# Third layer of a four-layer block: router on two column strips, transposes and expert-bias products in one PSUM bank, two input buffers, updates on three engines

**Profile.** The page is one execution under the profiler, slowest core; times in us unless marked ns, Lnnn a source line. Parts: engine busy times, 40 slices in busy tenths (PEclk is TensorE's granted clock), DMA queues, the critical chain, the costliest instruction groups (busy, mean ns, idle before and its releaser), DMA issues.

```text
span 605.6 us, 7770 instructions
## 1 busy us (share of the span) xinstructions
PE 587.4 (97%) x3005; PEld 468.1 (77%) x3005; DVE 250.1 (41%) x513; ACT 133.1 (22%) x226; POOL 177.0 (29%) x134
## 2 busy tenths in 40 slices
PE   7999999999999999999999999999999999988996
PEld 5788888888887888888888895848585788876884
DVE  4534326322236222262222232323232488858665
ACT  5322223222223222222222230101010023233222
POOL 2799952000002000020000034020200035558776
PEclk9999999999999999999999999999999999999999
DMA  8598200320003000010000272121410333210412
GB/s 294 203 372 309 70 2 0 84 72 0 0 0 87 0 0 0 0 18 0 1 0 1 87 243 48 39 48 27 129 16 2 88 87 87 34 18 2 140 52 105
DMA packets 51733, 41.86 MB, mean 69 GB/s; under 512 B 33024, under 2 KB 41984, under 8 KB 50944
## 3 DMA queue, kind: packets, MB, share of 16 engines
q1 hardware_dynamic: 49616, 30.48, 17.4%
q0 software_dynamic: 2016, 11.01, 5.1%
q10 hardware_dynamic: 80, 0.08, 0.0%
HBM read 23.44 MB, written 4.23 MB: 46 GB/s over the span
## 4 chain that ended last, share of the span: by engine, by line
PE 89%; DVE 7%; issue 1%; DMA 1%; ACT 0%; DVEq 0%; POOL 0%; POOLq 0%
PE ps L466 88%; DVE cT L865 2%; DVE c_lo L865 2%; DVE ex L865 1%; DMA pack_a<-in_pack_a 1%; DVE t L865 0%; DVE rest L1035 0%; PE ps L699 0%; PE ps L648 0%; DVE lg L865 0%; PE ps L610 0%; PE ps L654 0%; DVE wcat L865 0%; DVE c_lo_odd L865 0%; DVE m L1031 0%
## 5 line engine op out<-in xcount | busy, mean ns | idle before, releaser
L466 PE MATMUL ps<-c_lo,wl 128*128 128x512 f32 x448 | 175.9, 395 | 1.7 <-DVE c_lo L865 1.3
L466 PE MATMUL ps<-c_hi,wl 128*128 128x512 f32 x448 | 176.1, 397 | 0.2
L865 DVE TENSOR_TENSOR hff<-silu,ps 128x512 f32<-128x512 f32 x56 | 38.6, 689 | 170.9 <-PE ps L466 170.5
L466 PEld LDWEIGHTS ps<-c_lo,wl 128*128 128x128 f32 x448 | 83.9, 187 | 23.9 <-DVE c_lo L865 3.0
L466 PEld LDWEIGHTS ps<-c_hi,wl 128*128 128x128 f32 x448 | 84.1, 188 | 21.2 <-ACT c_hi L757 0.8
L466 PE MATMUL ps<-wl,h_hi 128*128 128x512 f32 x224 | 88.9, 397 | 0.0
L466 PE MATMUL ps<-wl,h_lo 128*128 128x512 f32 x224 | 88.8, 396 | 0.0
L865 DVE TENSOR_TENSOR cT<-ps,bias_bc 128x512 f32<-128x512 f32 x64 | 42.3, 685 | 81.1 <-PE ps L466 80.7
L359 POOL TENSOR_TENSOR c_lo<-cT,c_hi 128x512 fp32r<-128x512 f32 x8 | 10.7, 1342 | 179.7 <-ACT c_hi L757 179.7
L865 DVE TENSOR_TENSOR h_lo<-hff,h_hi 128x512 fp32r<-128x512 f32 x56 | 46.2, 825 | 39.2 <-ACT h_hi L757 39.2
L757 ACT ACTIVATE h_hi<-hff 128x512 fp32r<-128x512 f32 x56 | 35.4, 633 | 115.4 <-DVE hff L865 115.4
(11 more groups left out here) (146 smaller groups left out, 612.5 us busy)
## 6 DMA issues: line engine op xcount, KB each, us to landing
wl<-in_wl POOLq DMA_DIRECT2D x14, 768.0 KB, 9.4
xs<-in_x SPq DMA_DIRECT2D x4, 1024.0 KB, 7.5
x_all<-in_x SPq DMA_DIRECT2D x1, 4096.0 KB, 15.1
stg<-x_all SPq DMA_DIRECT2D x64, 64.0 KB, 2.0
xs<-x_all SPq DMA_DIRECT2D x4, 1024.0 KB, 4.8
out_x<-x_all SPq DMA_DIRECT2D x16, 256.0 KB, 2.0
bias_bc<-bias_dram SPq DMA_DIRECT2D x15, 256.0 KB, 4.3
wbase<-in_wbase SPq DMA_DIRECT2D x1, 1024.0 KB, 5.0
```

What stands on the lines that cost most here:

```text
L466: return pe.matmul(o, l, r, start=start, stop=stop)
L865: return dve.tensor_tensor(o, a, b, op)
```

**Starting point.**

| What | Value |
|---|---|
| median of 3 runs | 610.24 us (607.75 to 611.17) |
| span of the profiled execution | 605.6 us |
| TensorE busy, share of the span | 587.4 us, 97% |
| VectorE busy | 250.1 us, 41% |
| ScalarE busy | 133.1 us, 22% |
| GpSimd busy | 177.0 us, 29% |
| granted TensorE clock from 454.5 us on | 1.00 |
| chain that ended last: TensorE, VectorE | 89%, 7% |
| one bias addition of 128x512 on VectorE (`cT<-ps,bias_bc`, third layer) | 688 ns |
| one MAX8, one MATCH_REPLACE8 of 128x64 | 212, 209 ns |
| one ScalarE copy of 128x512 (`wT<-ps`) | 599 ns |
| TensorE busy in 474 to 490, 490 to 506, 506 to 520 us | 15.53 of 16, 15.53 of 16, 13.53 of 14 us |

**Reference program.**

```python
def _L2_cond_ref(x, embedding, ...):
    h = gelu(embedding @ W0 + b0); h = gelu(h @ W1 + b1)
    att = softmax(h @ W2 + b2)
    agg_w = einsum('bk,koi->boi', att, weight[..., 0])
    agg_b = att @ bias_k
    return einsum('boi,bih->boh', agg_w, x) + agg_b[:, :, None]

def _L2_ffn_ref(hidden_states, router_weight, router_bias, expert_bias):
    K_TOP = 8
    flat = hidden_states.reshape(T, H)                       # E = 64 experts
    logits = jnp.einsum('th,eh->te', flat, router_weight) + router_bias
    scores = jax.nn.softmax(logits, axis=-1)
    topk_w, topk_idx = jax.lax.top_k(scores, K_TOP)
    w_sum = topk_w.sum(axis=-1, keepdims=True)
    w_dense = jnp.zeros((T, E), dtype=scores.dtype).at[jnp.arange(T)[:, None], topk_idx].add(topk_w)
    bias_mix = jnp.einsum('te,eh->th', w_dense, expert_bias)
    return flat * w_sum + bias_mix

x = x + _L0_ffn_ref(_L0_cond_ref(x, ...), ...)
x = x + _L1_ffn_ref(_L1_cond_ref(x, ...), ...)
x = x + _L2_ffn_ref(_L2_cond_ref(x, ...), ...)
x = x + _L3_ffn_ref(_L3_cond_ref(x, ...), ...)
```

**Patch.** The logits are computed the other way round: the router weights (64 columns) are held in the array and the tokens stream past, 256 at a time, with two halves of the group on two strips of 64 array columns. ScalarE adds the router bias as it moves them to SBUF, and two transposes on TensorE bring them into token order for VectorE. The routing weights are divided by their own sum, and the transposes of the mixed tokens stay in PSUM, where the products with the expert biases are accumulated on top of them; one multiplication by the share of the kept weights then makes the update, on VectorE for banks 0 and 1 and on ScalarE and GpSimd for banks 2 and 3. The mixed tokens and the spread bias alternate between two buffers, the mixing reads `x_all` instead of a copy, TensorE's turn back comes after the mixing of the next group, and the loops over groups are unrolled. VectorE adds the bias of the next group's first chunk ahead of the routing and that of the other three behind it.

```diff
+        def cT2(g):
+
+            return xs if g % 2 else cT
+
+        def bias_of(l, g):
+
+            return bias_odd if l >= 2 and g % 2 else bias_bc
+
+        def bias_sem(l, g):
+
+            if l < 2:
+                return s_bias_bc[l], 16 * (g + 1)
+            return (s_bias_odd if g % 2 else s_bias_even)[l], 16 * (g // 2 + 1)
...
-            def stage(g):
-
-                before, done = (2, g * S) if g else (0, G * S)
-                sp.wait_ge(s_cond_mm[before], done)
-                sp.wait_ge(s_x_new[1], (g + 1) * GT)
-                sp.dma_start(xs[:], x_all[:, g * GT:(g + 1) * GT, :]).then_inc(s_staged[2], 16)
...
+            for h in range(2):
+                sp.dma_start(rbT[h * E2:(h + 1) * E2], A["rb2"][0:1, :].rearrange("o e -> e o")).then_inc(s_weights23, 16)
...
             def add_scaled(g):
-                pool.wait_ge(s_staged[2], (g + 1) * 16)
-                for j in range(GT):
-                    pool.wait_ge(s_t1, g * GT + j + 1)
-                    xg = x_all[:, ds(g * GT + j, 1), :]
-                    pool.tensor_tensor(xg, xg, t1[:, j:j + 1, :], ALU.add).then_inc(s_t1_added, 1)
-
-            with pool.Fori(1, G) as g:
-                block_diagonal(2, g)
-                add_scaled(g - 1)
-            block_diagonal(3, 0)
-            add_scaled(G - 1)
+                for n, j in enumerate(POOLED):
+                    pool.wait_ge(s_t1, g * len(POOLED) + n + 1)
+                    xg = x_all[:, g * GT + j, :]
+                    pool.tensor_tensor(xg, xg, t1[:, j], ALU.add).then_inc(s_x_pool2, 1)
...
             def cond_chunk(l, g, s, b):
                 for j in range(GT):
-                    x = x_all[:, g * GT + j, cols(s)] if l == 3 else xs[:, j, cols(s)]
+                    x = x_all[:, g * GT + j, cols(s)] if l >= 2 else xs[:, j, cols(s)]
                     ins = mm(bank(b)[:, cols(j)], x, blk[:, j])
                 ins.then_inc(s_cond_mm[l], 1)
 
+            def x2_ready(g):
+
+                pe.wait_ge(s_x_new[2], len(DVE2) * (g + 1))
+                pe.wait_ge(s_x_pool2, len(POOLED) * (g + 1))
+
             def cond(l, g, banks, before):
 
                 if l == 3:
-                    pe.wait_ge(s_x_new[2], GT * (g + 1))
+                    x2_ready(g)
+                elif l == 2:
+                    pe.wait_ge(s_x_new[1], GT * (g + 1))
...
             def router2(g):
                 pe.wait_ge(s_cT[2], S * (g + 1))
-                for j in range(GT):
-                    for s in range(S):
-                        ins = mm(bank(4)[:, j * P:j * P + NPAD], cT[:, s, cols(j)], wr2[:, s], s == 0, s == S - 1)
+                for s in range(S):
+                    c = cT2(g)[:, s].rearrange("p (a h n) -> p h a n", a=2, h=2)
+                    for h in range(2):
+                        ins = mm(bank(4)[h * E2:(h + 1) * E2, 0:2 * P], wr2[:, s, 0:E2], c[:, h], s == 0, s == S - 1)
                 ins.then_inc(s_router2, 1)
+
+            def turn_logits2(g):
+                pe.wait_ge(s_lgT2, g + 1)
+                for a in range(2):
+                    ins = pe.transpose(bank(4)[:, (2 + a) * P:(3 + a) * P], lgT2[:, cols(a)], ident)
+                ins.then_inc(s_logits2, 1)
...
-            def layer2(g, more):
-                for j in range(GT):
+            def c_back(g, js):
+                for j in js:
+                    if g and j in DVE2:
+                        pe.wait_ge(s_x_new[2], len(DVE2) * (g - 1) + DVE2.index(j) + 1)
+                    elif g:
+                        pe.wait_ge(s_t1, len(POOLED) * (g - 1) + POOLED.index(j) + 1)
                     for s in range(S):
-                        ins = pe.transpose(bank(j)[:, cols(s)], cT[:, s, cols(j)], ident)
-                    ins.then_inc(s_c_back, 1)
-                l, h = (2, g + 1) if more else (3, 0)
-                cond(l, h, SPARING, [nothing, nothing, nothing,
-                                      lambda: (turn_weights(g), pe.wait_ge(s_cT[l], S * h + 1))])
+                        pe.matmul(bank(j)[:, cols(s)], cT2(g)[:, s, cols(j)], ident, start=s == 0, stop=False,
+                                  is_transpose=True)
+
+            def layer2(g):
+                l, h = (2, g + 1) if g + 1 < G else (3, 0)
+                cond(l, h, SPARING, [nothing, lambda: turn_logits2(g), nothing,
+                                     lambda: pe.wait_ge(s_cT[l], S * h + 1)])
+                c_back(g, DVE2)
+                turn_weights(g)
+                c_back(g, POOLED)
                 pe.wait_ge(s_wT2, g + 1)
                 for j in range(GT):
-                    pe.wait_ge(s_t1, GT * g + j + 1)
-                    mm(bank(j), wT[:, cols(j)], eb_hi[:], True, False)
+                    mm(bank(j), wT[:, cols(j)], eb_hi[:], False, False)
                     mm(bank(j), wT[:, cols(j)], eb_lo[:], False, True).then_inc(s_product[2], 1)
-                if more:
+                if g + 1 < G:
                     router2(g + 1)
                 else:
                     pe.wait_ge(s_w_hi, 4)
                     router3(0)
-                pe.wait_ge(s_x_new[2], GT * (g + 1))
...
-            def scaled(g, j):
-                act.wait_ge(s_c_back, GT * g + j + 1)
-                act.activation(t1[:, j], bank(j), ACT.Copy, scale=stat[:, 3, j:j + 1]).then_inc(s_t1, 1)
-
-            def layer2(g, more):
+            def layer2(g):
+                act.wait_ge(s_router2, g + 1)
+                act.activation(lgT2[:], bank(4)[:, 0:2 * P], ACT.Identity, bias=rbT[:]).then_inc(s_lgT2, 1)
                 exp(s_shifted2, s_exp2, g, E2)
-                act.wait_ge(s_share, g + 1)
-                scaled(g, 0)
-                scaled(g, 1)
                 act.wait_ge(s_wcat_turned, g + 1)
                 copy(wT[:], bank(4)).then_inc(s_wT2, 1)
-                scaled(g, 2)
-                scaled(g, 3)
-                if more:
-                    act.wait_ge(s_t1_added, GT * (g + 1))
-
-            with act.Fori(0, G - 1) as g:
-                layer2(g, True)
-            layer2(G - 1, False)
+                act.wait_ge(s_share, g + 1)
+                if g:
+                    act.wait_ge(s_x_pool2, len(POOLED) * g)
+                for j in POOLED:
+                    act.wait_ge(s_product[2], GT * g + j + 1)
+                    act.activation(t1[:, j], bank(j), ACT.Copy, scale=stat[:, 3, j:j + 1]).then_inc(s_t1, 1)
+
+            for g in range(G):
+                layer2(g)
...
-            def cond(l, g, banks):
-                dve.wait_ge(s_bias_bc[l], 16 * (g + 1))
-                for s in range(S):
+            def cond(l, g, banks, chunks=range(S)):
+                dst = cT2(g) if l == 2 else cT
+                if chunks[0] == 0:
+                    dve.wait_ge(*bias_sem(l, g))
+                for s in chunks:
                     dve.wait_ge(s_cond_mm[l], S * g + s + 1)
-                    tt(cT[:, s], bank(banks[s]), bias_bc[:], ALU.add).then_inc(s_cT[l], 1)
+                    tt(dst[:, s], bank(banks[s]), bias_of(l, g)[:], ALU.add).then_inc(s_cT[l], 1)
...
             def route2(g):
 
                 link = linker(base2, PER2, g)
-                dve.wait_ge(s_router2, g + 1)
-                lt = bank(4).rearrange("p (j e) -> p j e", j=GT)[:, :, 0:E2]
-                link(tt(logit[:], lt, rb2[:].unsqueeze(1).broadcast_to([P, GT, E2]), ALU.add), True)
+                lt = bank(4)[:, 2 * P:4 * P].rearrange("p (j e) -> p j e", j=GT)
+                dve.wait_ge(s_logits2, g + 1)
+                link(dve.tensor_copy(logit[:], lt), True)
                 for j in range(GT):
                     ins = dve.max(m8[:, j], logit[:, j])
                 link(ins)
...
                 for j in range(GT):
                     ins = dve.match_replace(rest[:, j], m8[:, j], logit[:, j], LOWEST)
                 link(ins)
-                link(tt(rest[:], rest[:], logit[:], ALU.not_equal))
                 dve.wait_ge(s_exp2, g + 1)
-                dve.tensor_reduce(stat[:, 1], ex[:], AX, ALU.add)
-                link(tt(lg[:], ex[:], rest[:], ALU.mult))
-                dve.reciprocal(stat[:, 2], stat[:, 1])
-                dve.tensor_reduce(stat[:, 0], lg[:], AX, ALU.add)
-                link(dve.tensor_copy(wcat[:, :, 0:E2].bitcast(F32R), lg[:]))
-                tt(stat[:, 3], stat[:, 0], stat[:, 2], ALU.mult).then_inc(s_share, 1)
-                tt(wcat[:, :, E2:2 * E2], lg[:], wcat[:, :, 0:E2], ALU.subtract).then_inc(s_wcat, 1)
+                for j in range(GT):
+                    ins = dve.scalar_tensor_tensor(lg[:, j], rest[:, j], LOWEST, ex[:, j], ALU.is_equal, ALU.mult,
+                                                   accum_out=tsum[:, 0, j:j + 1])
+                link(ins)
+                link(dve.reciprocal(stat[:, 0], tsum[:, 0]))
+                link(tt(wcat[:, :, 0:E2].bitcast(F32R), lg[:], bc(stat[:, 0], E2), ALU.mult))
+                for j in range(GT):
```

(102 more changed lines are left out.)

**Outcome.** Run time went up by 0.66%.

The changed kernel takes 613.76 us (median of 4 runs, 613.14 to 614.53) against 610.19 us (607.75 to 611.17); the ratio is 1.0066, 95% interval 1.0046 to 1.0086. Before and after differ by more in the traces than in the medians. The profiled executions have a granted clock of 1.00 and spans of 605.6 and 611.3 us, 5.7 us apart. The kernel before was run again beside the experiments, in two sets of 13 with medians of 610.38 and 610.36 us. Of these 26 executions three had a mean clock of 1.00 and took 607.2 to 607.7 us, the other 23 had 0.993 to 0.997 and took 609.6 to 611.2 us. All four executions of the changed kernel had 1.00. The medians are 3.6 us apart.

A forecast was written before the change was run, and what follows sets the result against it. TensorE was taken to bound the third layer: 9.95 us plus a 2.0 us router gives 11.95 us a group against 12.18. Four groups save 1 us, quicker routing makes it 2 to 3: 608.5 us, range 603 to 614.5.

The forecast's parts named there:

- strips that take turns: Third layer's router: strongest way to a slower kernel; router stays at 3.4 us, wait adds 1.4 us a group, kernel 615 us.
- the split of the residual updates over three engines: Third layer's updates: claimed to lie off TensorE's path, as TensorE shows no wait for them today; no time added.
- The router: Third layer, each group: 16 records of 256 columns, two strips side by side, 3.55 us down to 2.0, 1.5 us less.
- The routing's wait: TensorE's wait for routing weights, each third-layer group: grows from 0.47 to about 1.5 us; 4.9 us of work fills 6.4.
- The two transposes: Added TensorE work in each third-layer group: two transposes at 0.11 us each, 0.2 us.
- The sum for a group: TensorE's order in one third-layer group: 6.45 + 3.5 = 9.95 us, with the router 11.95 against 12.18.
- further gain of 1 to 2 us from a quicker routing: Third layer's routing: shorter last instructions make it somewhat quicker, raising the four groups' gain from 1 to 2 to 3 us.

**Why the prediction was wrong.**

The forecast was 608.5 us, some 2 us faster than before; measured were 613.76 us against 610.19, slower by 0.66%. The direction was wrong: slower by over 0.5% had been given a chance of 0.22, faster by over 0.5% one of 0.42. That the median lies inside the stated range of 603 to 614.5 is luck, since what had been named as the way to a longer time, strips that take turns, did not happen.

**Main cause.** TensorE waits 7.0 us in four pieces (2.16, 2.18, 2.19 and 0.51 us) for the block-diagonal matrix of the next group, a wait that the kernel before did not have. Three of them, 6.5 us, lie in the third layer, and they are why it takes 53.7 us in place of 49.1; without them it would have been 1.9 us shorter than before. GpSimd builds the matrix only after its two residual additions, and these now wait for the last two expert-bias products of the group. With the matrix built ahead of the additions, and at a time when VectorE isn't routing, the kernel took 607.44 us, 6.3 us less, and a group 11.78 us in place of 13.99. That order on GpSimd alone turns the change from 0.66% slower to 0.36% faster than the kernel before (interval 0.20% to 0.53%).

**The step that failed** is the claim that the split of the residual updates over three engines lies off the path since TensorE shows no wait for it in the kernel before. The wait for the matrix was thus put at nothing, and it measured 2.2 us a group. No wait is not the same as room. Before, the matrix was ready 3.0 us after the router began and was asked for at 5.3, so there were 2.3 us of room. The change ate it from both sides: TensorE asks 3.4 us earlier (router shorter by 1.7 us, turning back, 1.75 us, moved behind the mixing), and the matrix is ready 1.0 us later, at 4.0, as its additions begin 0.5 us after the router. 2.3 - 3.4 - 1.0 gives a wait of 2.1 us; the trace has 2.16. The room of 2.3 us and the turning back of 1.75 us could be read from the trace before, the shorter router had been forecast, and the new place of the additions follows from the order of the program.

**The router** was forecast to fall from 3.55 to 2.0 us with two strips side by side; it fell to 1.88. With one strip it took 3.58 us and the kernel 7.4 us longer than the same kernel with two. So the strips do not take turns, and the time came out near the 615 us named for that case for another reason. The Trainium skill, "TensorE: Matmul & The Clock Gate", Part 3, has matmuls on different column groups run at the same time and measured 2.38 times the speed for three of them, 32 columns each. The trace agrees for two strips of 64 columns in float32: 3.58 / 1.88 = 1.9 times.

**The routing's wait** was forecast to grow from 0.47 to about 1.5 us a group; it grew to 1.58. The two transposes were put at 0.2 us and took 0.22. The sum for a group, 11.95 us, was met where the matrix was ready in time: 11.78 us in the first group, and 11.7 to 11.8 us in every group once the matrix was built behind the routing. The gain of the shorter router, 1.67 us a group, is thus mostly spent on this wait even in the best order: 12.18 - 11.78 = 0.4 us a group is left. The forecast's further gain of 1 to 2 us from a quicker routing beyond that sum did not show: from the copy of the logits to the last weights the routing took 4.6 us, where the sum had 4.5.

**What hid the cause at first.** With the matrix built ahead of the additions but as early as its data allowed, the kernel stayed at 613.63 us. The build, 1.04 us, ran beside the routing; in each group one VectorE instruction took 1.05 us in place of 0.22, and TensorE's wait for the weights rose from 1.58 to 2.41 us in every group. After that wait the granted clock fell to 0.50 in two of the four groups, which took 14.0 us in place of 12.6; why in these two is open, as the other two had the same wait. Moved by some 4 us, to behind the routing, the same build cost nothing. With the router on one strip the build began between the third and the fourth of these instructions, and it was the fourth that took 1.05 us. The Trainium skill, "GPSIMD Engine Reference", Specifications, says that GpSimd shares its SBUF interfaces with VectorE and contends with VectorE instructions that have two SBUF inputs. The trace agrees: the stretched instruction reads `rest` and `ex`, both in SBUF, and took 1.05 us.

**The medians and the clock.** At equal clock the change costs more than the 3.6 us between the medians. At a mean clock of 1.00 the kernel before took 607.2 to 607.7 us (three of 26 further executions), and the changed kernel 613.1 to 614.5 us (all four), some 6 us apart, as the 5.7 us between the traces. The other 23 executions of the kernel before had a mean clock of 0.993 to 0.997 and took 609.6 to 611.2 us; where their clock fell no trace shows. The same holds back the gain of the better order: at 1.00 the kernel with the matrix built behind the routing took 607.0 to 607.7 us, no less than the kernel before. Its third layer is 2.1 us shorter, 47.0 against 49.1 us, but begins 1.6 us later, as a first load came late; whether that belongs to the change is not shown. So the 0.36% stand for the medians alone.

It was not tried whether the unrolled loops and the second buffers cost or bring anything by themselves; in the kernel with the matrix built behind the routing, TensorE's waits in the layer, up to the fourth layer's router, are those for the routing weights alone.

**What to carry to other kernels.**

When a change shortens the bounding engine's work or moves it, list what every other engine must have ready for it, and write down by how much it is early today; compare that room with how much earlier it will be asked for. On an in-order engine, put what the bounding engine needs next ahead of work that nobody waits for, and give that work the place where its late input can hold nothing back. And when a piece is moved, look at what runs beside it in its new place: here 1 us of GpSimd work cost 0.83 us a group beside VectorE's routing and nothing 4 us later.

**What the runs showed of the hardware.**

- A GpSimd `tensor_tensor` of 1.04 us held a VectorE instruction with two SBUF inputs that began beside it until about its own end, 1.05 us in place of 0.22, in all four groups; with the build shifted against the routing it held another one, again for 1.05 us. VectorE additions of 128x512 with one input in PSUM were not held: three of them took 1.89 us with the same build beside them, and 1.89 us without it.
- The granted clock fell to 0.50 behind a TensorE wait of 2.41 us in two of four groups of one run, behind one of 2.05 us in one of four groups of another, and in no group of the profiled execution of the changed kernel, whose waits were 1.58 and 2.2 us. One fall cost 1.4 to 1.5 us. The length of the wait alone does not decide.
- Two matmuls of 64 output columns each on different strips, float32, 256 columns of moving data, took 1.88 us for 16 records, against 3.58 us for 8 records of 512 columns on one strip.
